# Edges in 64 buckets of 128 nodes with one-hot sums, in place of a full sort with segmented scans

**Profile.** One profiled execution on the slowest core, in us unless ns is written; L12 is line 12 of the kernel. 1 busy time (PEld: TensorE's weight loads), 2 busy tenths in 40 slices (PEclk: granted clock), 3 DMA queues, 4 the chain that ended last, 5 costly groups with the idle time before them and its releaser, 6 DMA issues. The chain is left out here.

```text
span 3879.0 us, 61707 instructions
## 1 busy us (share of the span) xinstructions
PE 2890.7 (75%) x17574; PEld 1810.5 (47%) x17574; DVE 2412.4 (62%) x5998; ACT 1463.7 (38%) x2737; POOL 1211.8 (31%) x1178
## 2 busy tenths in 40 slices
PE   0532688958999999999548882005799999959994
PEld 0432577843444444444245551005466666635662
DVE  9999888977878878787742222358544444443333
ACT  5310103526777778787525552004200001002221
POOL 0000005018777750000027777620012111123442
PEclk9999999979999999999759996555899999979997
DMA  6999761016767666675312221323233333324446
GB/s 242 364 381 410 300 238 44 0 74 239 274 223 259 236 235 257 222 258 211 136 23 75 70 69 42 103 64 119 91 109 111 109 106 109 105 67 128 130 126 188
DMA packets 275306, 635.01 MB, mean 164 GB/s; under 512 B 74465, under 2 KB 119656, under 8 KB 265854
## 3 DMA queue, kind: packets, MB, share of 16 engines
q1 hardware_dynamic: 196998, 501.91, 37.4%
q10 hardware_dynamic: 42184, 105.47, 7.5%
q0 software_dynamic: 36016, 26.45, 3.2%
HBM read 446.23 MB, written 189.29 MB: 164 GB/s over the span
## 5 line engine op out<-in xcount | busy, mean ns | idle before, releaser
L1849 PE MATMUL at_out<-at_pt,top_H 128*128 128x512 f32 x2048 | 960.8, 606 | 31.6 <-ACT at_agg L1703 31.6
L1693 ACT ACTIVATE at_rl<-at_qrow,at_less,at_steep 128x512 f32<-128x512 f32 x1024 | 748.2, 804 | 108.2 <-DVE at_pt L1777 79.3
L1777 DVE SCALAR_TENSOR_TENSOR at_pt<-at_rl,at_turned 128x1024 f32<-128x1024 f32 x512 | 626.7, 1224 | 174.2 <-PE at_out L1849 104.1
L2066 PE MATMUL at_out<-at_parts,at_a 128*128 128x387 bf16 x4096 | 686.2, 329 | 15.7 <-DVE at_parts L2139 15.7
L1849 PEld LDWEIGHTS at_out<-at_pt,top_H 128*128 128x128 f32 x2048 | 362.8, 190 | 371.7 <-issue 330.7
L2066 PEld LDWEIGHTS at_out<-at_parts,at_a 128*128 128x128 fp8e4 x4096 | 399.5, 98 | 289.3 <-issue 18.0
L1020 POOL DMA_INDIRECT rec<-at_part x304 | 404.4, 1330 | 103.6 <-issue 86.9
L1172 POOL DMA_INDIRECT runs_GT<-tab,runs_RC x352 | 337.1, 958 | 116.0 <-issue 105.4
L2014 POOL DMA_INDIRECT slots<-at_Y,at_dest x128 | 123.6, 965 | 634.1 <-DVEq L2244 598.0
L690 PE MATMUL pack_bp<-top_weights,sort_recs 128*128 128x8 bf16 x1696 | 75.7, 170 | 234.5 <-DMA sort_recs<-in_adj_dram 234.5
L2517 PE MATMUL ex_hp<-ex_XS,ex_WB 128*128 128x512 f32 (+1 forms) x472 | 217.5, 597 | 1.5 <-DMA ex_WB<-wts 1.5
(11 more groups left out here) (606 smaller groups left out, 4666.0 us busy)
## 6 DMA issues: line engine op xcount, KB each, us to landing
at_adj<-in_adj_dram SPq DMA_DIRECT2D x320, 512.0 KB, 3.7
sort_recs<-in_adj_dram SPq DMA_DIRECT2D x212, 512.0 KB, 8.9
adjT<-at_turned ACTq DMA_DIRECT2D x64, 1024.0 KB, 5.6
at_a<-adjT SPq DMA_DIRECT2D x128, 512.0 KB, 3.6
runs<-count_clear SPq DMA_DIRECT2D x131, 384.0 KB, 4.2
ex_WB<-wts SPq DMA_DIRECT2D x42, 533.0 KB, 3.6
y<-runs_YS ACTq DMA_DIRECT2D x65, 256.0 KB, 2.0
f_YB<-y SPq DMA_DIRECT2D x16, 1024.0 KB, 11.3
```

Source lines behind the costliest of these rows:

```text
L1693: ins = nc.scalar.activation(RL[v % NBUF][:, k, :], qrow[:], ACT.Relu, bias=less[:], scale=steep[:, u:u + 1])
L1777: nc.vector.scalar_tensor_tensor(out=PT[v % NBUF][:], in0=RL[v % NBUF][:], scalar=1.0, in1=AT[v // VP % 2][:, 2 * (v % VP):2 * (v % VP) + ...
L1849: ins = nc.tensor.matmul(OUT[:], H[:, u, :], PT[v % NBUF][:, k, :], start=(u == 0), stop=(u == T - 1))
L2066: ins = nc.tensor.matmul(OUT[:, g, x, 0:3 * D1], ones[c % NBUF][:, j, x * P:(x + 1) * P], parts[:, u].rearrange("p k d -> p (k d)"), start ...
```

**Starting point.**

| | us |
|---|---|
| three timed runs | 3878.47, 3884.8 (median), 3897.2 |
| the profiled execution, and its span | 3880.66, 3879.0 |
| `count`, 411.4 to 603.7 of the span | 192.3 |
| `place`, 603.7 to 853 (the next phase's first GpSimd work is at 854.5) | 250 |
| `runs`, first gather after 2000, ends before 2469 | about 460 |
| `carry`, 2469.3 to 2587 | 118 |
| a VectorE sum of two 128x4096 f32 tiles (line 452) | 4.43 |
| a VectorE reduction of 128x1024 f32, strided (line 1476) | 1.96 |

**Computes.**

```python
# L0_ffn, with M = 8192 nodes here; edge_index is (2, 524288), drawn from 0 .. 32767
h = (x_flat @ W_gat).reshape(M, HEADS, NUM_EXPERTS)            # 4 heads, 4 experts
src = jnp.concatenate([edge_index[0], loops])                  # a source >= M reads row M - 1
dst = jnp.concatenate([edge_index[1], loops])                  # a target >= M is dropped
a_src = (h * att_src).sum(-1)
a_dst = (h * att_dst).sum(-1)
e = jax.nn.leaky_relu(a_src[src] + a_dst[dst], negative_slope=0.2)
e_max = jax.ops.segment_max(e, dst, num_segments=M)
ee = jnp.exp(e - e_max[dst])
denom = jax.ops.segment_sum(ee, dst, num_segments=M)
alpha = ee / (denom[dst] + 1e-16)
msg = h[src] * alpha[:, :, None]
agg = jax.ops.segment_sum(msg, dst, num_segments=M).reshape(M, HEADS * NUM_EXPERTS) + b_gat
scores = _layernorm(agg, ln_gamma, ln_beta).reshape(M, HEADS, NUM_EXPERTS).mean(1)
# top 2 of 4 experts by score, softmax of the two, then the gated sum of four gelu MLPs
```

**Patch.** Phases `count` and `place` become one phase `bucket`. The histogram of the clamped edges stays as it was. The others are now only ranked within one of 64 tiles of 128 consecutive nodes, 64 edge columns at a time, with a one-hot of the tile number (64 x 64), a segmented scan, a product and a reduction. Self edges are no longer records. `runs` is gone, with its clearing, its stores and the 64 gathers from it. Phase `edges` walks `rounds` (at least 5) times 4 chunks of 16 columns; a column holds 128 records of one tile. Per chunk a one-hot of the node within the tile is turned on TensorE and looks up the target's logit part; the numerator is exp of the logit less an upper bound of the node's maximum; values are split into three bf16 parts and summed per node by the one-hot product. If the bound may be too far from the true maximum, the whole walk is done again for a next level (of 60 in the exponent). The MLP of a slab still stands beside each of the first 16 chunks, now with 2 PSUM banks for the hidden layer and 1 for the output (before: 4 and 2). A small phase `pre` makes the bound, and `nodes` the gates, which stay in SBUF.

```diff
...
-                    step(nc.vector.tensor_scalar(M, S[0][:], LOGF, None, ALU.arith_shift_right))
+                    step(nc.vector.tensor_scalar(M, S[0][:], LOGP, None, ALU.logical_shift_right))
...
-        with Phase(nc, "count") as pc:
-                    with sp.Fori(0, LMAX // CHUNK) as i:
-                        sp.dma_start(rows[:, bass.ds(i * CHUNK, CHUNK), :], clear[:]).then_inc(runs_out, 16)
...
-        with Phase(nc, "place") as pp:
...
-                        for c in range(GC):
-                            nc.vector.tensor_tensor_reduce(pick[:, c, :], LK[b][:, c, :], OF[b][:, :, c], 1.0, 0.0,
-                                                           ALU.mult, ALU.add, sel[:, b, c:c + 1]).then_inc(picked, 1)
...
-                            for c in range(GC):
-                                nc.vector.scalar_tensor_tensor(
-                                    out=hit[:, c, :], in0=DD[b][:, c * P:(c + 1) * P], scalar=dcol[b][:, c:c + 1], in1=before[:],
-                                    op0=ALU.is_equal, op1=ALU.mult, accum_out=rank[:, b, c:c + 1]).then_inc(hits, 1)
...
-                                nc.tensor.matmul(HR[:, 0:NF], OP[b][:, :, c], OF[b][:, :, c], start=False, stop=False,
-                                nc.tensor.matmul(LK[b][:, c, :], OPT[b][:, c, :], HS[c % 2][:], start=True, stop=True).then_inc(looked, 1)
...
+        with Phase(nc, "bucket") as pb:
...
+                    with dve.Fori(0, groups) as i:
...
+                        step.now(hots(hot[:], i))
+                        step.now(nc.vector.tensor_reduce(some[:], hot[:], AX.X, ALU.add))
+                        step.now(nc.vector.tensor_tensor(held[:], held[:], some[:], ALU.add))
...
+                    dve.sem_inc(held_ok, 1)
...
+                        step.now(hots(D1[:, :, 1:GB + 1], i))
+                        step.now(nc.vector.tensor_tensor_scan(ST[:].rearrange("p t c -> p (t c)"), keep[:].rearrange("p t c -> p (t c)"),
+                                                              D1[:].rearrange("p t c -> p (t c)"), 0.0, ALU.mult, ALU.add))
...
+                        step.now(nc.vector.tensor_tensor(ST[:, :, 1:GB + 1], ST[:, :, 1:GB + 1], D1[:, :, 1:GB + 1], ALU.mult))
+                        step.now(nc.vector.tensor_reduce(rank[:], ST[:, :, 1:GB + 1].rearrange("p t c -> p c t"), AX.X, ALU.add))
+                        step.now(nc.vector.tensor_scalar(ri[:, 0, :], rank[:], -1.0, 0.0, ALU.add, ALU.max))
...
+                        step.now(nc.vector.tensor_tensor(ri[:, 2, :], ri[:, 2, :], ri[:, 1, :], ALU.bitwise_or))
...
+                        dve.sem_inc(placed, 1)
...
-        with Phase(nc, "runs") as pr:
...
-                            dve.wait_ge(gt_in[b], i * (16 * CK) + 16 * CK + 16)
-                            now(nc.vector.tensor_tensor(own[:, :, 1:C1], GT[b][:, :, HE + NH:TW].rearrange("p c h -> p h c"),
-                                                        flag[:].unsqueeze(1).to_broadcast([P, NH, CK]), ALU.mult))
-                            now(nc.vector.tensor_tensor_scan(flat(HOLD[b][:]), flat(same[:]), flat(own[:]),
-                                                             0.0, ALU.mult, ALU.add))
...
-                            now(nc.vector.tensor_tensor_scan(flat(RW[b][:, 0:NH, :]), flat(pen[:]), flat(sum_in[:, 0:NH, :]),
-                                                             0.0, ALU.add, ALU.max))
...
-                            now(nc.vector.tensor_tensor_scan(flat(RW[b][:, NH:W, :]), flat(decay[:]), flat(sum_in[:, NH:W, :]),
...
-                        nc.scalar.copy(RN[b][:], RW[b][:, :, 1:C1].rearrange("p w c -> p c w")).then_inc(packed, 1)
...
-                        act.dma_start(nv[:, bass.ds(k * CK, CK), :], RN[b][:]).then_inc(rn_out[b], 16)
...
-        with Phase(nc, "carry") as pc:
...
-                    for f in range(NF):
-                        pool.indirect_dma_start(RE[:, f, :], None, runs, bass.IndirectOffsetOnAxis(ap=endi[:, f:f + 1], axis=0)).then_inc(run_in[f // QF], 16)
...
+                    def one_hots(g):
+                        now(nc.vector.tensor_copy(df[:], RC[g][:, :, 0]))
+                        now(nc.vector.tensor_tensor(OH[g][:], node_no[:].unsqueeze(1).to_broadcast([P, CK, P]),
+                                                    df[:].unsqueeze(2).to_broadcast([P, CK, P]), ALU.is_equal))
+                        dve.sem_inc(oh_ok, 1)
+                    def gather_sums(g, seen):
+                        dve.wait_ge(sc_ok, seen)
...
+                        for h in range(2):
...
+                            now(nc.vector.tensor_reduce(red[h][:], OUT[h][:, 0:HK * 3 * VW].rearrange("p (c k v) -> p c v k", c=HK, k=3), AX.X, ALU.add))
+                            now(nc.vector.tensor_tensor(acc[:, o:o + HK, :], acc[:, o:o + HK, :], red[h][:], ALU.add))
+                        dve.sem_inc(acc_ok, 1)
...
+                    n = levels_of(dve)
+                    with dve.Fori(0, n) as l:
...
+                        with dve.Fori(0, rounds) as r:
...
+                            for g in range(RG):
+                                k, b = (off + r) * RG + g, g % 2
+                                dve.wait_ge(lk_ok, k + 2)
...
+                                now(nc.vector.tensor_reduce(adv[:], LK[:, 0:CK * 3 * NH].rearrange("p (c k h) -> p c h k", c=CK, k=3), AX.X, ALU.add))
+                                dve.sem_inc(lk_read, 1)
+                                now(nc.vector.tensor_tensor(lim[:], adv[:], among(ext[:, 0:NH], CK), ALU.add))
+                                now(nc.vector.scalar_tensor_tensor(out=most[:], in0=lim[:], scalar=0.2, in1=lim[:], op0=ALU.mult, op1=ALU.max))
+                                now(nc.vector.tensor_scalar(most[:], most[:], shift[:], None, ALU.subtract))
+                                dve.wait_ge(gt_in[b], (off + r) * (32 * CK) + (g // 2 + 1) * (16 * CK))
...
+                                now(nc.vector.tensor_tensor(lg[:], GT[b][:, :, HE:HE + NH], adv[:], ALU.add))
+                                now(nc.vector.scalar_tensor_tensor(out=z[:], in0=lg[:], scalar=0.2, in1=lg[:], op0=ALU.mult, op1=ALU.max))
+                                now(nc.vector.tensor_tensor(z[:], z[:], most[:], ALU.subtract))
+                                now(nc.vector.tensor_scalar(z[:], z[:], LEVEL, None, ALU.min))
+                                dve.sem_inc(z_ok, 1)
+                                dve.wait_ge(w_ok, k + 1)
...
+                                now(nc.vector.tensor_tensor(heads(val[:, :, NH:VW]), heads(GT[b][:, :, 0:HE]), over(val[:, :, 0:NH]), ALU.mult))
+                                dve.sem_inc(gt_read, 1)
+                                dve.wait_ge(sc_ok, k + l + 1)
...
+                                now(nc.vector.tensor_copy(VP[b][:, :, 0, :], val[:]))
+                                now(nc.vector.tensor_tensor(rem[:], val[:], VP[b][:, :, 0, :], ALU.subtract))
+                                now(nc.vector.tensor_copy(VP[b][:, :, 1, :], rem[:]))
+                                now(nc.vector.tensor_tensor(rem[:], rem[:], VP[b][:, :, 1, :], ALU.subtract))
+                                now(nc.vector.tensor_copy(VP[b][:, :, 2, :], rem[:]))
+                                dve.sem_inc(vp_ok, 1)
+                                dve.wait_ge(rc_in[(g + 1) % RG], (off + r) * 16 + (16 if g + 1 < RG else 32))
...
+                                one_hots((g + 1) % RG)
+                                gather_sums((g - 1) % RG, k + l + 2)
...
+                    def turned_hots(k):
+                        act.wait_ge(lk_ok, k + 1)
+                        for h in range(2):
+                            act.wait_ge(turned, k * 2 + h + 1)
...
+                            nc.scalar.copy(OHT[:, h * HK:(h + 1) * HK, :].rearrange("p c e -> p (c e)"), TB[h][:]).then_inc(oht_ok, 1)
+                    def weights_of(k, b):
+                        act.wait_ge(z_ok, k + 1)
...
+                        nc.scalar.activation(val[:, :, 0:NH], z[:], ACT.Exp).then_inc(w_ok, 1)
...
+                            nc.scalar.activation(HH[e % 2][k], HP[:, k, :], ACT.Gelu, bias=b1col[:, e, k:k + 1]).then_inc(hid_ok, 1)
...
+                        with act.Fori(0, LEAD) as r:
+                            for g in range(RG):
...
+                                u = (l * NG + q) * NE
+                                hidden(u, 0)
+                                turned_hots(k)
+                                for e in range(1, NE):
+                                    hidden(u + e, e)
+                                    leave(l, q, u + e - 1, e - 1)
+                                weights_of(k, g % 2)
+                                leave(l, q, u + NE - 1, NE - 1)
+                        with act.Fori(LEAD, rounds) as r:
+                            for g in range(RG):
+                                k = (off + r) * RG + g
+                                turned_hots(k)
```

(80 more changed lines are left out.)

1035 lines of the change are left out of this document (405 added, 630 removed).

**Forecast.** The prediction took VectorE to set the sorting and TensorE, with a late one-hot, to hold the new edge walk. Its terms, 117 + 5 + 63 - 75, gave about 110 to 120 us less: 3770 us, range 3690 to 3870.

**After the run.** Run time went down by 3.5%.

The kernel after takes 3751.16 us in the median (3747.13 to 3751.68, 8 runs); the kernel before took 3886.51 us in the median of 8 runs taken beside it. The ratio is 0.965, with a 95% interval from 0.9636 to 0.9664: 3.5% faster. The forecast was 3770 us, with a range from 3690 to 3870.

A forecast was written before the change was run, and what follows sets the result against it.

The forecast's parts named there:

- Sorting: Sorting stage from 411 to 853 us, set by VectorE: about 325 us instead of 442, 117 saved.
- the histogram of the clamped edges: In sorting: 112 pairs of one-hots stay, 124 us and 25 us of waiting, about 150.
- five groups of 64 columns: In sorting: they replace some 292 us of old work, about 35 us per group and 175 in all.
- Packing: Packing stage: about 5 us saved besides the sorting.
- The walk's time: Edge walk: 26 us for 16 chunks, 20.6 for the last four, 35 for start and phase before: 535 us, 75 more.
- late one-hot: Edge walk: TensorE's look-up also waits for a one-hot that VectorE makes late in the chunk before.
- the gather gain is lost to TensorE: Edge walk: gathers alone would give 412 us, but TensorE's 18.6 us per MLP chunk plus new products outweigh that.
- The 48 small products: Edge walk: new TensorE work beside each MLP chunk, near 0.11 us each, taking its 18.6 us to 24 us.
- The pace of the gathers: Edge walk: GpSimd's gathers take 20.6 us per chunk of 16, so 20 chunks alone would give 412 us.
- Joining and gates: Old joining phase of 118 us loses its 64 gathers and carries; node arithmetic and gates remain at about 55: 63 saved.
- The other side: Edge walk: single-buffered PSUM makes TensorE and ScalarE take turns, MLP chunk 38 us, kernel about 3960 us; slower 0.10.
- One level: Edge walk: one level suffices if the logits' spread stays far under 60, as weights of this size suggest.

**Why the prediction was right, and which step of it was wrong.**

- **The main cause, in one number.** The kernel went from 3886.5 to 3751.2 us, and of the 130.2 us between the two profiled spans 115.2 came from the sorting stage (441.8 to 326.6 us). VectorE fills that stage before and after: it was busy 149 of the last 164 us of the old placing, and 126 of 134 us in the second part of the new phase. The old placing loop started a batch of 8 edge columns, over 30 VectorE instructions, every 5.2 us, and counting a batch had taken 1.2 us, so 64 columns took some 51 us. The new phase takes 7.4 us to count 64 columns and 28.1 us to rank them. The loops for counting and ranking fell from 248 to 178 us; another 30 us was arithmetic on all columns behind the old loop, which the new ranking replaces by small operations on 64 columns; the rest lay at the borders of phases. The rival, the dropped clearing of 50 MB, is ruled out: with the clearing put back alone the kernel took 3751.3 us.
- **Sorting, right in total, in part by luck.** The forecast kept the histogram of the clamped edges at 150 us and priced five groups of 64 columns at 35 us each from old rows of other sizes, 325 us in all; it was 326.6. The groups were right: 7.4 + 28.1 = 35.5 us each. The histogram took 135.0 us, before as after: the forecast had added the times of operations that overlap. The 14 us for the start of the phase and its borders were not in the sum, and the two errors all but cancelled. The scan was put at 10.5 us and took 8.8; of the five operations put at 3 to 8 us each, the one-hots took 2.3 and 4.4, the reductions 4.4 and 7.4, the product 4.4. Packing was to save 5 us and saved 0.5.
- **The walk's time, right; the reason, in part wrong.** Forecast: 26 us for each of the 16 chunks with an MLP, since TensorE would have 24 us of work in them and also wait for a late one-hot; 535 us with the small phase before. Measured: 26.6 us and 8.0 + 521.6 = 529.6 us. The late one-hot was real: moving only it forward took the kernel to 3706.9 us, 44 us less. The step that failed is "the gather gain is lost to TensorE". TensorE was busy 308.9 us in 399, 20.6 per chunk and not 24, some of it at 0.54 of its clock. The 18.6 us per chunk that the forecast started from is a sum over four rows of products (144.2 + 115.7 + 26.9 + 10.6 = 297 us) whose times overlap; TensorE's busy time in the whole old walk was 268.3 us, 16.8 per chunk. The 48 small products were priced at 5.3 us per chunk and took 3.3. Moving only the exponential forward on ScalarE, with every product kept, took the chunk to 23.0 us and the kernel to 3693.9, and TensorE's busy time to 18.7 us per chunk, at a granted clock of 0.94 in place of 0.82. What bound the chunks with an MLP was a ring of waits: the exponential behind three experts' gelus (14.5 us after its input was ready), the split and the one-hot behind the exponential, and TensorE's look-up, which stands in front of the MLP, behind the one-hot.
- **Where the gain of fewer gathers went.** GpSimd's own row tells it. 320 gathers at 0.95 us with 0.30 us between them are about 400 us, an estimate from single gathers of this trace. The row measured 505.7 us: 60.7 us of it were waits for a buffer that the ring freed late, and 37 us were gathers that took longer than 0.95 us. With the exponential moved, the waits for a buffer fell to 5.0 us and the row to 446.3, so that the gathers set the pace again. From run to run the row and the whole kernel moved together: by 45.8 and 44.3 us with the one-hot moved, by 59.4 and 57.3 us with the exponential moved, by 49.3 and 49.2 us with the MLP left out.
- **The pace of the gathers, wrong.** The forecast took 20.6 us per chunk from the old walk for the case that gathers set the pace. Without any MLP the new walk still took 22.5 us per chunk (the kernel 3701.9 us), since each chunk's one-hot on VectorE holds back the gather that GpSimd issues beside it. So even with the MLP for free the 20 chunks would not have taken 412 us but, by this pace, about 450. Before, the MLP was free: without it the old kernel took 3883.8 us, against 3883.0 with it.
- **Joining and gates, right in kind, too small.** 117.4 us became 46.7, where the forecast had 118 and 55. The 64 gathers from the old prefix buffer and the joining of neighbours are gone, and the node arithmetic is VectorE work on 1024 elements at 1.22 us each.
- **The other side** was to come from TensorE and ScalarE taking turns through fewer PSUM banks, with 38 us per chunk. The turns were there, in ScalarE's 79 us of waiting for the hidden products and 70 us for the outputs, but the chunk took 26.6 us and not 38. What part of the 26.6 the fewer banks cost is not shown: no run gave them back.
- **One level** was enough, as the 320 gathers show.
- **Why the sum was high.** The forecast's terms add up to 110 us saved; the two spans differ by 130.2. The walk cost 60.4 us more and not 75 (it had taken 469 us before, not 460, and took 5 us less than forecast after); the joining and gates gave 70.7 and not 63; the attention block and all that follows the gates ran 4.2 us shorter; packing gave 4.5 us less and sorting 1.8 less: 14.6 + 7.7 + 4.2 - 4.5 - 1.8 = 20.2 us.

Left open: both moves, of the one-hot and of the exponential, were not tried together. With the exponential moved GpSimd waited only 12 us beyond its gaps between gathers (5.0 for a buffer, 7.0 for the first records), so more could come only from the 32 us by which its gathers exceed 0.95 us each, from the gaps, or from fewer gathers; no run tried that.

**What to carry to other kernels.**

When work is moved into a pipeline that already carries other work, follow one item round the engines in program order. A short operation queued behind long unrelated ones on the same engine (an exponential behind three experts' gelus) can hold up the whole loop: moving it alone, with nothing left out, gained 57 us here. Test a claim that an engine is the bottleneck by reordering with the work kept, before believing its busy share. Read the pace of a loop from the spacing of one instruction per turn, but on the engine that issues furthest ahead, and add up that engine's busy and idle time over the whole loop: the products stood 23.0 us apart where the gathers that set the pace stood 22.0 apart. When adding rows of overlapping operations for a forecast, check the sum against the engine's busy time in a window (297 against 268 us here). On one-hot ranking, wide groups with a scan and a reduction took 35.5 us for 64 columns where the narrow steps took 51; the new phase also answers a smaller question (the place within one of 64 tiles), and no run parts the two.

**What the runs showed of the hardware.**

- **VectorE operations hold back an indirect DMA that GpSimd issues beside them.** Seen for the one-hot and the subtraction of the split, both with two inputs in SBUF. A gather took 0.95 us alone, 2.89 us when issued 0.2 us into a one-hot of 2.29 us, 1.20 us beside a subtraction of 0.49 us. In each of these cases it ended about 0.8 us after VectorE's operation. The one-hots themselves always took 2.29 us: only GpSimd paid. Doubling the one-hot added 19.4 us to the gathers in total and 20 us to the kernel. The Trainium skill's page "SBUF — State Buffer", in "SBUF: two separate sides", has VectorE and GpSimd share one pair of ports as an exclusive lock that the first to start holds for its whole instruction; VectorE takes it also with an operation of two SBUF inputs, but only against a GpSimd operation that reads SBUF. The trace agrees that such an operation holds GpSimd back. In the other direction it shows no lock: a subtraction that started 0.15 us after a gather took 0.49 us, as the others did, so VectorE did not wait for the gather that was first.
- **TensorE's clock can fall and rise within every turn of a 27 us loop.** With 4.3 us of work in 9.9, the next 6.7 us ran at a granted 0.54 and the 10.9 us after that at 1.00 (2.4 GHz), so that two like pairs of products took 3.75 and 1.88 us. In each of the 15 turns the first 6.7 us behind the look-up show 0.54 to 0.80 and the 10 us behind them 1.00. With the exponential moved forward and every product kept, the granted clock over the 16 chunks was 0.94 in place of 0.82 and TensorE's busy time 29 us shorter. The Trainium skill's page "TensorE: Matmul & The Clock Gate", in "Part 1: The HAM clock gate", gives the two levels, half rate and full; the windows here agree.
- **50 MB of stores beside VectorE and TensorE cost nothing**: VectorE's busy time from 411 to 604 us was 155.6 us with the DMA engines 75% busy and 156.5 us with them 6% busy.
